# A token-mixing kernel whose first stage is written out without a loop

## The chip, the cores and the metric

The kernel runs on one core of one Trainium2 chip. Times are device microseconds (us), the median over runs. The engines are TensorE (PE, with its weight loads PEld), VectorE (DVE), ScalarE (ACT), GpSimd (POOL) and SyncE (SP), which issues DMAs only.

## What is computed

The input x is 16 images of 128 x 128 tokens with 128 channels, float32. Two layers follow each other, each added to its input:

```python
# conv layer, on v = layernorm over channels of x; 64 complex channels
fg = sigmoid(v @ Wf + bf + 2); ig = sigmoid(v @ Wi + bi); d = softplus(v @ Wd + bd) * 0.1
A, B = DFT of the zero-padded 7 x 7 taps; |A| scaled to 0.95 * sigmoid(|A|)
inp = d * ig * (B * v)                   # complex product
h = 0; 16 times: h = fg * (A * h) + inp  # a 2 x 2 matrix per token and channel
x = x + h
# ffn layer, on t = layernorm over channels of x, the tokens of an image in order
Wt = batchnorm(t @ W.T); y = 0
for each token in order: y = sigmoid(Wt[token] + y @ V.T)
x = x + y
```

The kernel does not step 16 times: it works out the powers of the 2 x 2 matrix from its trace and determinant.

## The kernel before

**Stage 1** does the conv layer in 128 rows r. A row is one line of 128 tokens of all 16 images, so a tile has 128 partitions (tokens) by 16 x 128 elements. `row(r, m)` is written once for each engine, and each engine has a program of its own; `m` is r modulo 10 and picks buffers (X has 5, others 2). The work is pipelined over five rows: in the body for r an engine does pieces of rows r, r-1, r-2, r-3 and r-4, in an order set by hand, and `on(r - k)` leaves out pieces of rows that don't exist. Semaphores count up over all of stage 1; a wait is always against a count worked out from r (`pe.wait_ge(xn0, r)`).

- TensorE turns the normalised tokens (ps_turn), multiplies by the gate weights (ps_gate, 12 groups of 4), adds pairs of buffers by a product with the identity (ps_add; L280, L286, L293 and L294, L300), and sums up a Gram matrix of layer 2 (ps_gram).
- VectorE has about 80 operations in a row. Its body begins with L732 (k_coef, of row r-3); L746 follows four operations later; L790 is the input vector's first product, which reads ps_add after L293 and L294; and the body ends with L890 (prod_b of row r-1).
- ScalarE normalises and applies the activations; its body begins with L513.
- GpSimd does four products and two powers of a row (L460 to L502), and issues the DMAs that add one buffer to another: L492 adds n_coef to det (KK += NN), and L300 on TensorE waits for it (`n2_added`).
- SyncE loads x and one row of the DFT table, and stores the sum x1 and its norms to DRAM.

What this case turns on is `rows(eng, row)`, L191 to L199, which runs a body for all rows. Rows 0 to 9 are emitted by Python as plain code with r a constant.
```python
with eng.Fori(1, ROWS // 10) as i:
    for m in range(10):
        row(10 * i + m, m)
```

**Stage 2** does the ffn layer by cutting the tokens of each image into 32 chunks that run side by side, with two warm-up blocks of 8 steps, 64 blocks, and a check of the chunks' starts that can call for another sweep. Its blocks run in a loop of their own, four to a pass (L977, 14 passes), inside two loops over sweeps (L990, L993). TensorE (L1139, L1167) and ScalarE (L1233) hand each step to each other; VectorE normalises ahead (L1297) and adds the result (L1310).

Of the kernel before, what the change touches and what calls it, by code (L numbers as in the profile page):

```python
# [26 lines left out]
def metaformer(nc, x, gate_w, gate_b, taps, dft, ident_in, ffn_w, ffn_v, gamma, beta, out):  # L27
    NB, ROWS, P, C = x.shape
# [16 lines left out]
    with ExitStack() as whole:  # L45
# [13 lines left out]
        with ExitStack() as ctx:  # L59
# [127 lines left out]
            LAST_DEPTH = 4  # L187
# [2 lines left out]

            def rows(eng, row):  # L191

                for r in range(1 * 10):
                    row(r, r % 10)
                with eng.Fori(1, ROWS // 10) as i:  # L195
                    for m in range(10):
                        row(10 * i + m, m)
                for r in range(ROWS // 10 * 10, ROWS + LAST_DEPTH):
                    row(r, r % 10)  # L199

            def fixed(r):
# [17 lines left out]
            def _(sp):  # L219
# [8 lines left out]
                def row(r, m):  # L228
# [11 lines left out]
                    if on(r - 4):  # L240
# [7 lines left out]
                        for i, src in enumerate((rstd2, nmr2)):  # L248
                            sp.dma_start(norm_rows[i, bass.ds((r - 4), 1)].rearrange("o w b -> w (o b)"), src[:, :]).then_inc(norm_stored, 16)

                rows(sp, row)
                sp.wait_ge(x1_stored, 16 * ROWS)
                sp.wait_ge(norm_stored, 32 * ROWS)

            @block.tensor
            def _(pe):
# [47 lines left out]
                def row(r, m):  # L304
# [134 lines left out]
                    if on(r - 2):  # L439
                        bank_free(ADD_READERS, 2, 11, r)  # L440
                        add_up(1, 1, PAS[(m - 2) % 2], PBuf).then_inc(ah_sums_2, 1)

                rows(pe, row)

            @block.gpsimd
            def _(pool):
# [3 lines left out]
                def row(r, m):  # L450
# [42 lines left out]
                    if on(r - 1):  # L493
# [8 lines left out]
                        TT(DT1[:, :, :], FPROD[:, :, :], coef[(m - 1) % 2][:, 3, :].unsqueeze(1).broadcast_to([P, NB, H]), ALU.mult)  # L502

                rows(pool, row)

            @block.scalar
# [908 lines left out]
```

## Time and profile before

| | |
|---|---|
| median of 3 runs | 7111.9 us (7096.74 to 7120.8) |
| profiled execution | 7111.34 us |
| its span, first to last instruction | 7109.3 us |
| instructions | 116781 |
| busy PE / DVE / ACT / POOL | 90% / 89% / 82% / 45% |
| mean granted TensorE clock | 0.973 |

How to read it: the busy shares are over both stages. Stage 1 takes about four fifths of the span (GpSimd is busy in 32 of 40 equal slices, and idle in stage 2). Register and branch instructions are not counted as busy; they appear under the sequencers' names (PEldq, DVEq, ACTq, POOLq, SPq) in the view of a source line. "issue" as the releaser of a wait means that nothing which the profile shows had to come first. Queue q0 holds the DMAs that GpSimd issues, q1 those of SyncE, and q8 and q14 bring instructions.

### The profile page before, as it was taken

The page shows a single profiled execution, that of the slowest core. Times are in us where ns is not written, and L with a number is a line of the kernel's source. Part 1 is how long each engine was busy: PE and PEld are TensorE (multiplying, and loading weights), DVE is VectorE, ACT ScalarE, POOL GpSimd, SP SyncE. Part 2 cuts the span into 40 slices and gives each one's busy share as a digit, 9 for nine tenths or more (in the row PEclk, how much of TensorE's full clock was granted, in tenths as well). Part 3 has the DMA queues.
Part 4 walks back from the last instruction along what each step waited for, and adds up shares of the span by engine and source line. Part 5 has one row for each costly group of instructions (what it writes and reads, how often), then busy time and mean ns, then how long its engine had stood idle before and what let it go on. Part 6 is the DMA issues. An engine that isn't in the chain of part 4 may idle for free. (4 is left out here: it accounts for less than half of the span.)

```text
span 7109.3 us, 116781 instructions
## 1 busy us (share of the span) xinstructions
PE 6409.4 (90%) x33294; PEld 4564.9 (64%) x33294; DVE 6336.0 (89%) x14185; ACT 5796.9 (82%) x11641; POOL 3193.4 (45%) x1925
## 2 busy tenths in 40 slices
PE   7999899898989989899898998988999689999998
PEld 5666566565655556566555665656566478888887
DVE  7999999999999999999999999999999756666664
ACT  8999899898989989899898998989999555555554
POOL 4555555555555555555555555555555300000000
PEclk9999999999999999999999999999999899999999
DMA  6888788787878878788788887878888668888887
GB/s 139 170 174 173 166 174 174 161 177 165 179 169 173 174 170 172 165 174 173 167 173 171 178 172 163 173 167 171 173 173 172 137 157 202 202 202 202 202 201 157
DMA packets 1067109, 1232.39 MB, mean 173 GB/s; under 512 B 86608, under 2 KB 902736, under 8 KB 1033808
## 3 DMA queue, kind: packets, MB, share of 16 engines
q0 software_dynamic: 165888, 671.16, 50.1%
q1 hardware_dynamic: 900688, 554.81, 29.7%
q8 instruction: 251, 4.11, 0.2%
q14 instruction: 282, 2.31, 0.1%
HBM read 284.13 MB, written 270.53 MB: 78 GB/s over the span
## 5 line engine op out<-in xcount | busy, mean ns | idle before, releaser
L280 PE MATMUL ps_add<-prod_a,ident 128*128 128x512 f32 x1024 | 600.5, 671 | 310.1 <-DVE prod_b L878 306.6
L1233 ACT ACTIVATE y_t<-ps_z,vec 128x256 f32<-128x256 f32 x1056 | 499.3, 473 | 456.9 <-PE ps_z L1167 456.9
L1310 DVE TENSOR_TENSOR out_half<-x_block,ps_out 128x512 f32<-128x512 f32 x512 | 351.2, 687 | 485.2 <-PE ps_out L1135 475.9
L1139 PE MATMUL ps_z<-ln_t,ws_t 128*128 128x256 f32 x2112 | 628.0, 379 | 1.4 <-ACT ln_t L1212 1.4
L1167 PE MATMUL ps_z<-y_t,v_t 128*128 128x256 f32 x2104 | 627.5, 380 | 0.0
L475 POOL TENSOR_TENSOR rstd_x<-var,minus_half 128x16 f32<-128x16 f32 x128 | 489.8, 3827 | 301.3 <-DVE var L727 301.3
L484 POOL TENSOR_TENSOR rstd_x<-var,minus_half 128x16 f32<-128x16 f32 x128 | 482.4, 3769 | 263.3 <-DVE var L727 263.3
L1297 DVE TENSOR_SCALAR ln_block<-x_block,norm 128x128 f32<-128x128 f32 x2112 | 578.0, 341 | 13.6 <-DMA x_block<-x_dram 9.3
L286 PE MATMUL ps_add<-xn,ident 128*128 128x512 f32 x1024 | 506.4, 618 | 88.7 <-DVE prod_a L746 56.8
L280 PE MATMUL ps_add<-prod_b,ident 128*128 128x512 f32 x1024 | 580.4, 651 | 0.0
L499 POOL TENSOR_TENSOR det<-forget 128x1024 f32<-128x1024 f32 x128 | 302.1, 2361 | 531.3 <-DVE k_coef L740 531.3
L293 PE MATMUL ps_add<-prod_a,ident 128*128 128x512 f32 x1024 | 524.8, 594 | 0.0
L294 PE MATMUL ps_add<-prod_b,ident 128*128 128x512 f32 x1024 | 523.8, 593 | 0.0
L633 ACT ACTIVATE ln_x<-x_row,nmr_x,rstd_x 128x128 f32<-128x128 f32 x1024 | 408.1, 481 | 71.3 <-DVE nmr_x L881 71.3
L280 PEld LDWEIGHTS ps_add<-prod_a,ident 128*128 128x128 f32 x1024 | 179.9, 210 | 438.8 <-issue 373.4
L1139 PEld LDWEIGHTS ps_z<-ln_t,ws_t 128*128 128x128 f32 x2112 | 401.1, 190 | 56.0 <-ACT ln_t L1212 1.8
L1212 ACT ACTIVATE ln_t<-ps_in 128x512 f32<-128x512 f32 x528 | 300.9, 596 | 148.4 <-PE ps_in L1126 140.6
L478 POOL TENSOR_TENSOR half<-half,det 128x1024 f32<-128x1024 f32 x128 | 307.1, 2400 | 225.6 <-ACT half L600 225.6
L651 ACT ACTIVATE ln_x<-x_row,nmr_x,rstd_x 128x128 f32<-128x128 f32 x1024 | 406.6, 483 | 0.0
L280 PEld LDWEIGHTS ps_add<-prod_b,ident 128*128 128x128 f32 x1024 | 214.8, 210 | 283.1 <-issue 283.1
L286 PEld LDWEIGHTS ps_add<-xn,ident 128*128 128x128 f32 x1024 | 187.7, 194 | 292.9 <-issue 189.2
L294 PEld LDWEIGHTS ps_add<-prod_b,ident 128*128 128x128 f32 x1024 | 194.8, 190 | 245.3 <-issue 245.3
(236 smaller groups left out, 19958.7 us busy)
## 6 DMA issues: line engine op xcount, KB each, us to landing
x_block<-x_dram SPq DMA_DIRECT2D x264, 512.0 KB, 5.9
x_row<-in_x_dram SPq DMA_DIRECT2D x256, 512.0 KB, 5.8
soft<-soft_relu POOLq DMA_DIRECT2D x128, 1024.0 KB, 7.2
x_row<-prod_a POOLq DMA_DIRECT2D x256, 512.0 KB, 5.3
x_row<-inp_vec POOLq DMA_DIRECT2D x256, 512.0 KB, 5.2
x_dram<-x_row SPq DMA_DIRECT2D x128, 1024.0 KB, 6.0
out_dram<-out_half SPq DMA_DIRECT2D x1024, 128.0 KB, 3.1
forget_sum<-forget POOLq DMA_DIRECT2D x128, 512.0 KB, 11.4
```

Source lines behind the costliest of these rows:

```text
L280: last = nc.tensor.matmul(psA[bank][:, :, :], ident[:, :], four(t, g), start=t is terms[0], stop=t is terms[-1])
L286: last = nc.tensor.matmul(psA[bank][:, :, :].rearrange("p a b -> p (a b)"), ident[:, :], halves(buf, h)[:, :, k * H:(k + 1) * H], start=k ...
L293: nc.tensor.matmul(out, ident[:, :], four(own, g), start=True, stop=False)
L294: return nc.tensor.matmul(out.rearrange("p b (k c) -> p b k c", k=2), ident[:, :], four(shared, g)[:, :, 0:H].unsqueeze(2).broadcast_to([P ...
L475: TT(rstd1[:, :], moment[0][5][:, :], minus_half[:, :], ALU.pow).then_inc(root1_ready, 1)
L484: TT(rstd2[:, :], moment[1][5][:, :], minus_half[:, :], ALU.pow).then_inc(root2_ready, 1)
L633: last = nc.scalar.activation(LNX[:, b, 0:C], X[(m - 3) % 5][:, b, :], ACT.Identity, bias=nmr2[:, b:b + 1], scale=rstd2[:, b:b + 1])
L651: last = nc.scalar.activation(LNX[:, b, 0:C], X[(m - 3) % 5][:, b, :], ACT.Identity, bias=nmr2[:, b:b + 1], scale=rstd2[:, b:b + 1])
L1139: nc.tensor.matmul(psZ[g][t % 2][:, 0:HALF], ws_t[:, :], LNT[n_slot % 2][:, chunks(g), t, :], start=True, stop=False)
L1167: nc.tensor.matmul(psZ[g][t % 2][:, 0:HALF], v_t[:, :], rhs, start=False, stop=True).then_inc(z_ready[g], 1)
L1233: nc.scalar.activation(Y[slot % 2][:, chunks(g), t, :], psZ[g][t % 2][:, 0:HALF].rearrange("p (j b) -> p j b", b=NB), ACT.Sigmoid, bias=ve ...
L1297: last = V.tensor_scalar(LN[slot % 2][:, j, :], XT[slot % 4][:, j, :], NORM[slot % 2][:, j:j + 1], NORM[slot % 2][:, TILES + j:TILES + j + ...
```

## The change

`rows` emits all 132 bodies as plain code with constant r. The bodies, their order, the buffers, the semaphores and the counts waited for are the same. `fixed(r)` is then true everywhere, so no register holds a row number. Every line behind the change moves up by five (L890 becomes L885).

```diff
             def rows(eng, row):
 
-                for r in range(1 * 10):
-                    row(r, r % 10)
-                with eng.Fori(1, ROWS // 10) as i:
-                    for m in range(10):
-                        row(10 * i + m, m)
-                for r in range(ROWS // 10 * 10, ROWS + LAST_DEPTH):
+                for r in range(ROWS + LAST_DEPTH):
                     row(r, r % 10)
```

## Rows read from the trace of the kernel before

**Rows 1.** The page: span; instruction queues: packets, MB, share of 16 engines

```profile
span 7109.3 us, 116781 instructions
...
q8 instruction: 251, 4.11, 0.2%
q14 instruction: 282, 2.31, 0.1%
```

**Rows 2.** Line L890: count, ns min/median/max, first and last start in us

```profile
L890 DVE TENSOR_TENSOR prod_b<-ps_add,coef x111: 682/684/686, 384.4 to 5192.8; 128x512 f32<-128x512 f32 x111
...
L890 DVE TENSOR_TENSOR prod_b<-ps_add,coef x9: 684/684/684, 5192.8 to 5535.3; 128x512 f32<-128x512 f32 x9
...
L890 DVE TENSOR_TENSOR prod_b<-ps_add,coef x7: 684/684/684, 5192.8 to 5449.1; 128x512 f32<-128x512 f32 x7
...
L890 DVE TENSOR_TENSOR prod_b<-ps_add,coef x7: 682/684/686, 126.1 to 384.4; 128x512 f32<-128x512 f32 x7
```

**Rows 3.** Straight rows: us; busy PE, PEld, DVE, ACT, POOL; clock, DMA

```profile
5192.80:5535.30 342.50, 311.17 (x1553) 207.39 (x1552) 338.92 (x722) 313.33 (x626) 201.17 (x121) 0.98 0.81 171
```

**Rows 4.** VectorE's waits in the looped part: total us, times, longest

```profile
DVE inp_vec L790 <- PE ps_add L294: 64.3, 77, 1.5
DVE k_coef L732 <- issue: 38.3, 8, 5.7
DVE prod_a L746 <- issue: 13.8, 9, 2.0
```

**Rows 5.** L195: TensorE's branches; VectorE at one edge; ScalarE's wait behind it

```profile
L195 PEldq COMPARE_BRANCH  x11: 83/6497/6740, 803.6 to 5181.7; - x11
...
L195 DVEq COMPARE_BRANCH  x1: 72/72/72, 813.9 to 813.9; - x1
L195 DVEq FUSED_REGOPS  x1: 92/92/92, 821.0 to 821.0; - x1
...
ACT in_gate L513 <- issue: 19.7, 10, 2.0
```

**Rows 6.** L890 across two edges, without one, and in the last pass

```profile
L890 DVE TENSOR_TENSOR prod_b<-ps_add,coef x2: 684/684/684, 814.7 to 866.2; 128x512 f32<-128x512 f32 x2
...
L890 DVE TENSOR_TENSOR prod_b<-ps_add,coef x2: 683/684/684, 2133.3 to 2178.4; 128x512 f32<-128x512 f32 x2
...
L890 DVE TENSOR_TENSOR prod_b<-ps_add,coef x2: 682/683/684, 866.2 to 908.9; 128x512 f32<-128x512 f32 x2
...
L890 DVE TENSOR_TENSOR prod_b<-ps_add,coef x9: 682/684/684, 4847.6 to 5192.8; 128x512 f32<-128x512 f32 x9
```

**Rows 7.** TensorE's code packets, 795 to 825 us and 880 to 910

```profile
q8 instruction: 4, 0.07, 0.9%
...
q8 instruction: 1, 0.02, 0.2%
```

**Rows 8.** TensorE in a 43.5 us row; packets there, and one row earlier

```profile
5457.91 1.10 PE L300 MATMUL ps_add<-k_coef,ident 128*128 128x512 f32 x2 [0.63 <-DMA det<-n_coef]
...
q8 instruction: 1, 0.02, 0.7%
...
q1 hardware_dynamic: 268, 0.02, 4.8%
```

**Rows 9.** TensorE's waits for the DMA at L300, whole run

```profile
PE ps_add L300 <- DMA det<-n_coef: 44.2, 51, 1.5
```

**Rows 10.** TensorE's code packets in 330 us of straight rows

```profile
q8 instruction: 12, 0.20, 0.2%
```

**Rows 11.** Stage 2's loop: TensorE's branch; all DMA queues of 1020 us

```profile
L977 PEldq COMPARE_BRANCH  x14: 76/208/248, 5901.6 to 6990.6; - x14
...
DMA packets 419038, 205.84 MB, mean 202 GB/s; under 512 B 17150, under 2 KB 419038, under 8 KB 419038
q1 hardware_dynamic: 419038, 205.84, 87.6%
```

**Rows 12.** One pass of stage 2's loop, columns as in Rows 3

```profile
5985.40:6069.10 83.70, 83.70 (x518) 74.56 (x517) 54.51 (x160) 46.81 (x100) 0.00 (x0) 1.00 0.88 202
```

## The prediction

> **What bounds the kernel now.** First the page: the profiled execution took 7111.34 us for a span of 7109.3 us, so 2.0 us lie around the span; the median of the three runs is 7111.9 us (7096.74 to 7120.8), 0.6 us above that execution, and I put sum and median on one scale [rows 1]. In stage 1 I take one instruction as a clock: L890, the last VectorE instruction of a row body. It stands once in each row from row 1 on. In a stretch of eight rows written out without the loop (starts 5192.8 to 5535.3 us, nine records) a row takes 342.5 / 8 = 42.81 us, and VectorE is busy 338.92 of the 342.5 us, 99% [rows 2, 3]. So VectorE bounds a row; TensorE (311 us), ScalarE (313 us) and GpSimd (201 us) have slack there. The whole looped part, from the L890 of row 9 to that of row 119, takes 5192.8 - 384.4 = 4808.4 us for 110 rows, 43.71 us a row [rows 2]. Something costs 0.9 us a row more than in the rows without the loop.
>
> **Where that lies.** The waits of VectorE in the looped part show it: 38.3 us in 8 times of up to 5.7 us at L732, the first VectorE instruction of a row body, released by "issue", by nothing that the profile knows; 13.8 us in 9 times at L746; and 64.3 us at L790 [rows 4]. Line 195 is the loop. Its branch on VectorE takes 72 ns, but the sequencer's first instruction behind it (FUSED_REGOPS, which steps the row registers) starts at 821.0 us where the branch started at 813.9: 7.1 us in which VectorE is given nothing new. TensorE's branch itself lasts 6.5 us in the median and 83 ns at the least, which I read as the one that falls through. ScalarE stands still up to 2.0 us without a releaser at its first line, L513, ten times [rows 5]. The row with that edge takes 866.2 - 814.7 = 51.5 us, the next one 42.7 [rows 6]. And around the edge queue q8 moves four packets in 30 us, against one in another 30 us of the same loop [rows 7]. This is an instruction queue with 16 KB a packet (4.11 MB / 251 [rows 1]), TensorE's as I read it: the code behind a taken branch is fetched anew.
>
> **The change part by part.**
>
> 1. *Ten taken branches go* (11 passes, so 10 jumps back, on each of five engines at once). TensorE's 6.5 us and GpSimd's and ScalarE's lie in slack or in VectorE's shadow; what counts is the row clock, which has all of it. Bound from the rows of the loop itself: the last pass, with no jump behind it, has 5192.8 - 4847.6 = 345.2 us for eight rows, 43.15 us a row [rows 6]; 110 rows at that pace are 4746.5 us, so the jumps cost at least 4808.4 - 4746.5 = 61.9 us, 6.2 us each. The two VectorE waits without a releaser, L732 and L746, sum to 38.3 + 13.8 = 52.1 us [rows 4]; the rest is what they set off.
>
> 2. *The clean rows get a little shorter.* A row costs either 42.7 or about 43.5 us. Six rows of the straight stretch take (5449.1 - 5192.8) / 6 = 42.72 us [rows 2]; the next costs 0.8 more. There TensorE waits 0.63 us at L300 for the DMA that adds n_coef to det, and in 8.1 us ahead of it q8 moves a packet; in the same 8.1 us one row earlier, the last of the six short ones, it has none (the instruction queues' rows are absent behind q1's) [rows 8]. VectorE then waits for TensorE at L790. TensorE waited so 51 times in stage 1, 0.87 us each [rows 9]. I take 4 us, half of that stretch, as the time in which a packet hurts. In the loop the page ends stand at the same places of each ten rows, and about four or five of ten are hit (43.15). In straight code they drift from row to row. 12 packets in 330 us of straight rows [rows 10] make one per 27.5 us, so a 4 us window is hit in 15% of rows: 42.72 + 0.15 x 0.8 = 42.84. Measured over all straight rows in steady state, (384.4 - 126.1) + (5535.3 - 5192.8) = 600.8 us for 14 rows [rows 2], it is 42.91. 110 rows: 4712 us by the first, 4720 by the second, a gain of 96 or 88 us including part 1. I take 90.
>
> By the Trainium skill ("Runtime: NRT & Kernel Launch", section "Instruction fetch mechanics") sequential fetching is nearly free, as an engine dispatches more slowly than the next page comes. By that every row would take 42.72 us. The trace shows it hidden in most rows and not in those where the packet meets the late DMA; the sum by it is the third case below.
>
> 3. *Register instructions go* (ALU_OP, FUSED_REGOPS, MOVE: semaphore counts and DRAM addresses worked out from the row). I cost them at nothing: they run on the sequencers beside the engines. Straight rows already have none, and their short row (42.72) is no shorter than the loop's (42.7) [rows 2, 6]. The cover is the time by which each sequencer runs ahead of its engine; were it gone, every looped row would be longer than every straight one.
>
> 4. *Semaphores, buffers, DMAs.* Waits on constants replace waits on registers, with equal values; DMAs go through the same two queues, q0 and q1, in straight rows [rows 8], and no instruction passes another. Nothing.
>
> 5. *Longer code.* 110 rows are fetched once each, in place of ten rows eleven times: the same volume, less what the jumps fetch anew. Starting up and the first ten rows are as before.
>
> 6. *Stage 2* keeps its own loop (L977), whose branch takes 208 ns on TensorE, and in 1020 us of it all 419038 packets are q1's, none is an instruction packet [rows 11]: its body stays in the engines' memories. It only moves to other addresses. Nothing.
>
> Sum: 7111.3 - 90 = 7021 us. Since that execution stands at the median, the forecast for the median is 7021 us too, 1.3% less. A difference of over 0.3% (21 us) is about what can be told from no change here.
>
> **The rivals.**
>
> - *Same pace as now's clean looped rows.* The fetches might hit the late DMA as often in straight code. Only the jumps go: 7111.3 - 61.9 = 7049 us. For it: 14 straight rows are few. Against: they average 42.91, and the fixed places come from the loop. 0.08.
> - *Fetching wholly hidden.* 110 x 42.72 = 4699.2, a gain of 109 us: 7002 us. For it: six such rows in succession. Against: the slower row behind them. 0.08. It is the page "Runtime: NRT & Kernel Launch" of the Trainium skill taken at its word.
> - *The jumps cost little or the change does less than it says.* If the wait at L732 were not the branch's, but a delay that the next row has to bear anyway, it would come back elsewhere, and the time would be 7111 us. For it: "issue" names no releaser, and the wait at L732 stands there 8 times for ten edges. Against: no straight row has such a wait. 0.03. "Advanced Engine Details and Errata" of the Trainium skill, section "Control Flow Timing", gives about 108 ns for a compare-and-branch; by that alone ten jumps would be worth 1 us. The trace has 83 ns for the one that falls through and 6.5 us for the taken ones, on TensorE [rows 5].
> - *Slower: stage 2's body no longer held.* The code before it grows, so that its loop starts elsewhere in a page. If TensorE and ScalarE had to fetch at each of its 13 jumps back, as in stage 1, that would cost up to 13 x (6.7 + 2.0) = 113 us, with the longest of either, where TensorE is busy all of a pass (83.70 of 83.70 us) [rows 5, 12]. Less the 90, 7134 us, slower by 0.3%. It decides once both engines refetch; TensorE alone, 87 us, would end at 7108. Against: per pass there are 1035 TensorE records (518 and 517) in stage 2, about 3880 in ten stage-1 rows (1553 and 1552 in eight) [rows 3, 12], so the held amount lies between, and a shift adds less than a page of 16 KB. 0.03.
>
> **How the numbers follow.** The forecast has 0.78. Its own range is 7021 plus or minus 15: 8 us from the two ways of part 2, and the spread of the runs before (24 us from lowest to highest), part of which I put down to the jumps themselves, which cost between 2.4 us (a row of 45.1) and 8.8 us each [rows 6]. Taking in most of the two neighbouring cases gives 6998 to 7050. Faster by over 0.3%: 0.78 + 0.08 + 0.08 = 0.94; within 0.3%: 0.03; slower: 0.03.
>
> **What would show each step.** Right: no 5 us wait "issue" at what is now L732 (five lines up in the changed kernel) and no row over 45 us in steady state; the row clock from row 9 to row 119 near 4718 us; about a fifth of the rows at 43.5 us, at drifting places; 20 to 35 fewer instruction packets of q8 (251 now) and well over 50 fewer of q14 (282 now) [rows 1]; stage 2, from its first warm-up to the end, as long as now. Wrong: waits of several us without a releaser in the middle of straight rows (fetching falls behind); a mean row over 43.1 us; instruction packets inside stage 2's loop.

## The result and the profile after

The changed kernel takes 7068.31 us (median of 5 runs, 7066.84 to 7069.87), the kernel before 7104.09 us (5 runs, 7096.74 to 7120.8): ratio 0.9945, 95% interval 0.9931 to 0.9960. That is faster by 0.55%, where 1.3% was forecast, and the time lies 18 us above the top of the forecast's range. The changed kernel's runs spread over 3 us, those of before over 24.

The page of the changed kernel: the span, and the instruction queues with packets, MB and share.

```profile
span 7067.3 us, 108350 instructions
...
q8 instruction: 217, 3.56, 0.2%
q14 instruction: 268, 2.20, 0.1%
```

Against [rows 1] there are 34 packets of q8 fewer, but only 14 of q14. Next the row clock (L885, before L890) in two windows (count, ns, first and last start), and the waits of VectorE in the rows that had been looped (total us, times, longest):

```profile
L885 DVE TENSOR_TENSOR prod_b<-ps_add,coef x111: 682/684/686, 385.8 to 5112.3; 128x512 f32<-128x512 f32 x111
...
L885 DVE TENSOR_TENSOR prod_b<-ps_add,coef x9: 682/684/684, 5112.3 to 5455.0; 128x512 f32<-128x512 f32 x9
```

```profile
DVE inp_vec L785 <- PE ps_add L289: 47.9, 77, 1.6
DVE prod_b L756 <- PE ps_add L281: 8.6, 46, 0.2
...
DVE half L734 <- issue: 0.3, 1, 0.3
```

110 rows take 5112.3 - 385.8 = 4726.5 us, where they took 4808.4 [rows 2]: stage 1 gained 81.9 us. The waits without a releaser are gone (38.3 + 13.8 us in [rows 4], 0.3 now). But the span is only 42.0 us shorter. Of the other 40, 38 are lost at the very end, in the closing passes of the outer loop over sweeps (L983, before L988; the inner one is L986, before L991, and L990 and L993 are the tests of the flag inside them). When the first sweep has left the flag at zero, each engine still makes the eight passes of the outer loop, without its body: read the flag (L984), branch over the body (L985), jump back (L983). Ahead of them stage 2 is as long as it was: from the row clock of row 119 to ScalarE's first branch of the closing passes it is 7093.4 - 5192.8 = 1900.6 us before and 7013.8 - 5112.3 = 1901.5 after. The branches of L983, changed kernel first, then the kernel before (L988), with ns min/median/max and first and last start:

```profile
L983 ACTq COMPARE_BRANCH  x8: 40/45/54, 7013.8 to 7067.0; - x8
...
L983 SPq COMPARE_BRANCH  x8: 40/45/45, 7020.3 to 7029.1; - x8
```

```profile
L988 ACTq COMPARE_BRANCH  x8: 40/45/50, 7093.4 to 7101.5; - x8
...
L988 SPq COMPARE_BRANCH  x8: 40/45/45, 7100.3 to 7109.0; - x8
```

Before, ScalarE's eight took 8.1 us and SyncE left last, at 7109.0. Now SyncE leaves at 7029.1, and ScalarE's take 53.2 us, to 7067.0: 7067.0 - 7029.1 = 37.9 us in which the other engines are done. One slow pass of ScalarE, and the packets of q14 in 40 us of them:

```profile
L984 ACTq SEQ_ASSERT  x1: 18/18/18, 7046.2 to 7046.2; - x1
...
L985 ACTq COMPARE_BRANCH  x1: 45/45/45, 7047.7 to 7047.7; - x1
...
L983 ACTq COMPARE_BRANCH  x4: 45/45/45, 7034.0 to 7059.0; - x4
```

```profile
q14 instruction: 25, 0.20, 1.8%
```

Between SEQ_ASSERT and the branch behind it, neighbours in the code, 1.5 us pass. A pass lasts (7059.0 - 7034.0) / 3 = 8.3 us, and 25 packets in 40 us are 5.2 a pass; counted from branch to branch, the first of the seven passes has 3 packets and each of the six others 5. In the kernel before, the window from 7097.5 us on has no packet of any queue:

```profile
DMA packets 0, 0.00 MB, mean 0 GB/s; under 512 B 0, under 2 KB 0, under 8 KB 0
```

Two questions are left: why ScalarE fetches in every closing pass, and which engine's jump had cost what in stage 1.

### The profile page after: what moved, and what is told of

The parts are those of the page before. It is cut to its first block and busy times, and to the rows that moved or that the text cites. A ratio compares the mean times of both kernels' runs of the same rounds, so it can differ in the third digit from the quotient of the medians.

```text
span 7067.3 us, 108350 instructions
## 1 busy us (share of the span) xinstructions
PE 6386.4 (90%) x33294; PEld 4559.0 (65%) x33294; DVE 6327.2 (90%) x14185; ACT 5798.9 (82%) x11641; POOL 3212.7 (45%) x1925
## 5 line engine op out<-in xcount | busy, mean ns | idle before, releaser
L281 PE MATMUL ps_add<-xn,ident 128*128 128x512 f32 x1024 | 487.5, 598 | 34.0 <-DVE prod_a L741 34.0
L455 POOL TENSOR_TENSOR trace<-forget_sum,coef 128x1024 f32<-128x1024 f32 x128 | 345.8, 2701 | 2.0 <-DMA forget_sum<-forget 2.0
```

The costliest lines, as they stand in the source:

```text
L281: last = nc.tensor.matmul(psA[bank][:, :, :].rearrange("p a b -> p (a b)"), ident[:, :], halves(buf, h)[:, :, k * H:(k + 1) * H], start=k ...
```

## The experiments

All are against the kernel before, run on the same chip; most medians are of four runs or more, that of pad16 of two. "Rows" is the time of rows 9 to 119 by the row clock, "slow rows" how many of the 109 intervals from row 10 on exceed 43.2 us (counted from the starts), "end" the last start of ScalarE's and of SyncE's branch of the outer loop over sweeps. Rows, slow rows and ends are read from one profiled execution of each kernel. That of the kernel before took 7111.3 us, 7 us above the median of its runs, so differences in these columns carry some us of scatter.

| kernel | jumps in stage 1 | rows | slow rows | end ACT / SP | median us | ratio, 95% |
|---|---|---|---|---|---|---|
| before | all five | 4808.4 | 57 | 7101.5 / 7109.0 | 7104.1 | |
| changed | none | 4726.5 | 26 | 7067.0 / 7029.1 | 7068.3 | 0.9945 (0.9931, 0.9960) |
| pad16 | none | 4721.9 | 23 | 7016.6 / 7024.2 | 7026.3 | 0.9887 (0.9868, 0.9907) |
| pad64 | none | 4724.2 | 25 | 7018.7 / 7025.3 | 7027.7 | 0.9896 (0.9880, 0.9913) |
| pad128 | none | 4723.7 | 25 | 7063.3 / 7026.0 | 7066.5 | 0.9951 (0.9934, 0.9967) |
| v_straight | all but VectorE | 4766.6 | 58 | 7059.6 / 7066.6 | 7067.9 | 0.9951 (0.9934, 0.9968) |
| pe_straight | all but TensorE | 4761.0 | 33 | 7058.8 / 7066.1 | 7066.5 | 0.9937 (0.9920, 0.9955) |
| pe_v_straight | ScalarE, GpSimd, SyncE | 4731.7 | 27 | 7026.3 / 7034.5 | 7037.6 | 0.9904 (0.9887, 0.9920) |
| v_loop | VectorE | 4749.0 | 31 | 7089.6 / 7053.1 | 7091.3 | 0.9985 (0.9975, 0.9994) |
| pe_loop | TensorE | 4755.5 | 56 | 7094.0 / 7057.9 | 7094.9 | 0.9982 (0.9972, 0.9992) |
| soft_half | all five | 4735.2 | 16 | 7026.5 / 7035.0 | 7025.8 | 0.9884 (0.9868, 0.9901) |
| before_swap | all five | 4722.7 | 16 | 7012.3 / 7021.2 | 7024.3 | 0.9888 (0.9868, 0.9908) |
| swap16 | none | 4705.2 | 6 | 6997.2 / 7005.0 | 7006.0 | 0.9857 (0.9841, 0.9874) |

### The place of the code: pad64, pad128, pad16

```diff
             @block.scalar
             def _(act):
+                for _ in range(64):
+                    act.sem_inc(padding, 1)
                 act.wait_ge(setup, SETUP_STEPS)
```

pad128 has 128 and pad16 has 16 in its place.

> The changed kernel with 64 semaphore increments ahead of ScalarE's stage 1, where ScalarE waits for the setup anyway. They move all later ScalarE code by 64 instructions, half of the 128 that an 8 KB packet of queue q14 holds (8192 bytes at 64 bytes an instruction). In the changed kernel's trace the eight closing passes over L983 take ScalarE 53 us (7013.8 to 7067.0), with an instruction packet every 1.6 us or so, and a pause between SEQ_ASSERT and COMPARE_BRANCH in each pass from the third on. Theory A (where a page of code ends within the loop head decides): the pauses go, ScalarE leaves by about 7025, SyncE is last, and the time falls by about 38 us to 7030. Rival B (the fetches belong to the longer program or to the distance between loop head and loop end, whatever the place): still 7068, with the same packets at the end. Rival C (noise of the end of a run): the tail differs from run to run; the profile shows it in between.

> The same with 128 increments, a whole packet of 128 instructions, so that the place of every ScalarE instruction within its page is that of the changed kernel again. Theory A: the slow closing passes are back, 7068 to 7071 us (the increments themselves are hidden behind the loads at the start). If any shift of the code cured it, 7030. Rival B: 7068 as well, but then with 64 increments too.

> The changed kernel with 16 increments ahead of ScalarE's stage 1. Theory A refined: what hurts is that the end of a page of 128 instructions falls inside the five instructions of the loop head (between SEQ_ASSERT and COMPARE_BRANCH), so that a closing pass needs five pages (25 packets in 40 us, 8.3 us a pass) where four are held. 16 instructions move the page end out of the head: closing passes of 1.2 us, time near 7029. Rival (head and end of the loop must be moved by a larger part of a page): 7068 again.

Theory A held three times (7030, 7068 to 7071 and 7029 us were expected). 64 increments make the kernel 41 us faster, 16 do so too, and 128, a full packet of ScalarE's code, bring the slow end back. The q14 packets of the runs are 268 changed, 269 with 128, 238 with 64 and 237 with 16. On the pages of the profile of pad128 and then of pad16:

```profile
q14 instruction: 269, 2.20, 0.1%
```

```profile
q14 instruction: 237, 1.94, 0.1%
```

So the place within a page of code decides (a page is what one packet brings, 128 instructions), not the program's length. It is not a shorter period either: with pages of 64 instructions, or of any number that divides 64, pad64 would have been slow too. That an instruction is 64 bytes, which makes 128 of an 8 KB packet, is from the Trainium skill ("Perfetto Trace Analysis", section "The 4-stage abstract model"); the period of 128 in these runs agrees. The reading that goes with it: with the page end inside the loop head, the head is on two pages, so that head, loop end and what is fetched ahead of each are five pages, against four otherwise, and five are more than ScalarE holds. The 5 packets in each of the six passes speak for it; how many pages are held was not measured by itself. The Trainium skill ("Runtime: NRT & Kernel Launch", section "Instruction fetch mechanics") gives most engines 32 KB, two blocks of 16 KB. Here q8 moves 16 KB a packet and q14 8 KB, and for the size of ScalarE's pages the measurement decides; that 32 KB would be four pages of 8 KB is an estimate from that page's figure, and no run here shows it.

### One engine's jumps at a time

Each engine's call of `rows` names whether it keeps the loop:

```diff
-            def rows(eng, row):
+            def rows(eng, row, loop):
+                if not loop:
+                    for r in range(ROWS + LAST_DEPTH):
+                        row(r, r % 10)
+                    return
...
-                rows(v, row)
+                rows(v, row, False)
```

> Only VectorE's stage 1 is written out; the four other engines keep their loop. Theory: VectorE bounds a row, and its own 7 us without instructions at a jump back is what the row clock pays; the others' stalls have slack. Then nearly all of stage 1's gain is had: rows 9 to 119 in 4740 us or less (4808.4 before, 4726.6 changed), and as ScalarE's code has not moved the end stays short: 7111 - 65 = 7046 or less. Rival: TensorE's stall of 6.5 us counts alone too, as VectorE waits for its sums within a few us: then at least half of the cost stays, rows 9 to 119 in 4770 or more, time 7075 or more.

> The reverse: all engines written out except VectorE, which keeps its loop. Theory (VectorE's own stall is the cost): rows 9 to 119 stay near 4790 to 4800, and the time is 7111 - 15 + 38 (ScalarE's slow closing passes, since its code is that of the changed kernel) = 7134, slower than before. Rival (the stalls of the other engines make up the row's loss): rows 9 to 119 in 4760 or less.

> Only TensorE's stage 1 is written out; VectorE, ScalarE, GpSimd and SyncE keep the loop. In the kernel before, VectorE's own gap behind its branch is 7 us at seven of ten jumps, where GpSimd had issued the 1 MB DMA of soft 1.1 to 2.2 us before the branch, and 2.9 us at the three where it was issued 0.3 us before; and it is 2.8 us at all ten with VectorE alone in the loop. Theory: TensorE's stall of 6.5 us makes VectorE late, and a late VectorE asks for its code behind that DMA. So without TensorE's jump all ten gaps of VectorE are 2.8 to 3.2 us, no row is over 46.5 us, rows 9 to 119 take 4750 to 4765, and the time is near 7060 (ScalarE's code unmoved, so a short end). Rival (VectorE's 7 us come from the DMA load alone, whoever else jumps): most gaps stay at 7 us, rows of 50 us and more, rows 9 to 119 over 4780.

> The reverse: TensorE alone keeps the loop. Theory: its 6.5 us per jump costs a row about 2.5 us, as with the four other engines in the loop (45.1 to 46.3), and its code pages meet the late DMA in the same rows of each ten again, as in the kernel before (57 of 109 rows over 43.2 us, 26 in the changed one). Rows 9 to 119: 4726 + 10 x 2.5 + 30 x 0.8 = 4775, at least 4760. Time 7117 with ScalarE's slow closing passes. Rival (ScalarE's and GpSimd's jumps made up the cost of that run): rows 9 to 119 near 4740.

> TensorE's and VectorE's stage 1 written out, ScalarE, GpSimd and SyncE in the loop. The two single ones took 42 and 48 us off rows 9 to 119 (4766.6 and 4760.9 against 4808.4). Theory: what is left of the loop then is ScalarE's 2.4 us per jump, which costs a row 2 us at the most: 4727 to 4745 us for rows 9 to 119, and since ScalarE's code has not moved, the end is short: 7026 to 7045 us. Rival (ScalarE's and GpSimd's jumps are what kept edges at 45 to 46 us in both single ones): 10 x 3 us over the changed kernel, 4755 or more, 7056 or more.

The theory of the first pair fell. v_straight came between theory and rival, near the rival (4766.6 us of rows, 4770 or more by the rival), and v_loop came out as its rival said (4749.0, where 4790 to 4800 was expected, and 7091 us, not 7134). Without VectorE's jumps 41.8 us go from the rows, without the four others' 59.4; together that is 101, where all give 81.9. So part of the price seems to need both VectorE's jump and another's; on these sums alone that would not be clear of the scatter. Which part, the branch of VectorE with the next instruction of its sequencer shows, first in the kernel before, then in pe_straight:

```profile
L195 DVEq COMPARE_BRANCH  x1: 63/63/63, 2131.1 to 2131.1; - x1
L195 DVEq FUSED_REGOPS  x1: 85/85/85, 2134.0 to 2134.0; - x1
```

```profile
L199 DVEq COMPARE_BRANCH  x1: 72/72/72, 813.7 to 813.7; - x1
L199 DVEq FUSED_REGOPS  x1: 92/92/92, 816.5 to 816.5; - x1
```

Here the gap is 2.9 and 2.8 us, not the 7.1 us of the edge in [rows 5]. In the kernel before, seven of the ten gaps are 6.3 to 7.1 us and three 2.9 to 3.2; in pe_straight, and in v_loop, all ten are 2.8 to 3.1. What differs is how long before the branch GpSimd issued its DMA of soft. The issues in the kernel before, at an edge with 7.1 us and at one with 2.9 us (start, us):

```profile
812.19 0.90 POOL L488 DMA_DIRECT2D soft<-soft_relu  x1
812.81 1.18 POOL L492 DMA_DIRECT2D det<-n_coef  x1
```

```profile
2130.78 0.89 POOL L488 DMA_DIRECT2D soft<-soft_relu  x1
2132.04 0.85 POOL L492 DMA_DIRECT2D det<-n_coef  x1 [0.37 <-issue]
```

VectorE's branch comes 1.7 us after that issue of 1 MB in the one (813.9) and 0.3 us in the other (2131.1). At all seven long gaps it comes 1.1 to 2.2 us after it, at the three short ones and at all ten of pe_straight and of v_loop 0.3. In the 5 us after the first, queue q0 takes 97.8% of the engines' time and no instruction packet starts; after the second one starts within 1.9 us:

```profile
q0 software_dynamic: 139, 0.97, 97.8%
q1 hardware_dynamic: 28, 0.00, 0.6%
```

```profile
q0 software_dynamic: 30, 0.25, 63.7%
q14 instruction: 1, 0.01, 1.8%
```

The reading is that TensorE's 6.5 us make VectorE late, and a late VectorE asks for its code behind 1 MB. The seven long gaps together are 27 us more than seven of 2.9 us. In the kernel before, TensorE's branch took 6.5 to 6.7 us at the seven edges where VectorE was late and 4.4 to 6.3 at the three others. pe_straight confirmed the gaps, at 4761.0 us of rows where 4750 to 4765 was expected. Five of its edge rows are longer than the bound of 46.5 us, up to 49.5. In the three of 49 us VectorE waits 0.8 to 0.9 us for ScalarE at L784 (L780 in the kernel before), and that operation then takes 4.0 to 4.1 us, not 1.2; what stretches it is open. It does so in two edge rows of the kernel before too (53.7 and 53.2 us, 4.2 and 3.5 us for it), in three of v_straight and in two each of pe_v_straight and soft_half, but in none of v_loop and pe_loop, where ScalarE has no jump, nor of before_swap.

With VectorE's jumps gone too (pe_v_straight) 4731.7 are left, and with all 4726.5. In this order the 81.9 us are 47.4 for TensorE's jumps, 29.3 for VectorE's, and 5.2 for the three others'. By the medians of the runs, each against the kernel before beside it, the three steps (the last to pad16, whose end is short) are 39, 28 and 12 us. The split depends on the order: with VectorE's jumps alone (v_loop) the rows cost 22.5 us more than in the changed kernel. pe_loop shows what TensorE's alone cost: 29 us, not the expected 49, and in another way than expected. Only three of its rows are over 44.5 us, but 56 are slow, 30 more than in the changed kernel; at 0.8 us each they make some 24 of the 29. So most of it is pages that meet the late DMA, not the jump.

That q8 is TensorE's is shown too: it has 251 packets in each kernel whose TensorE loops and 217 in each where it doesn't.

### The late DMA: soft_half, before_swap, swap16

soft_half has `halves(SP, 0), halves(RL, 0)` for `SP[:, :, :], RL[:, :, :]` in L488; the second half of soft lacks its addition, so it leaves out a part of the work. before_swap, and swap16 on top of pad16, exchange two blocks of GpSimd's row:

```diff
+                    if on(r - 2):
+                        pool.wait_ge(level2, 6 * (r - 2) + 4)
+                        pool.sem_inc(pool_step, 1)
+                        nc.gpsimd.dma_start(KK[:, :, :], NN[:, :, :], accum_op=ALU.add).then_inc(n2_added, 16)
                     if on(r - 1):
                         pool.wait_ge(soft_log, r)
                         pool.sem_inc(pool_step, 1)
                         nc.gpsimd.dma_start(SP[:, :, :], RL[:, :, :], accum_op=ALU.add).then_inc(soft_added, 16)
-                    if on(r - 2):
-                        pool.wait_ge(level2, 6 * (r - 2) + 4)
-                        pool.sem_inc(pool_step, 1)
-                        nc.gpsimd.dma_start(KK[:, :, :], NN[:, :, :], accum_op=ALU.add).then_inc(n2_added, 16)
```

> The kernel before, with only the first half of soft added by GpSimd's DMA: 512 KB in place of 1 MB. The second half of the addition is left out. Theory (VectorE's code packet queues behind that DMA): where VectorE comes late its gap falls from 7 us to about 5, and edges cost 1.5 to 2.5 us less each; rows 9 to 119 in 4780 to 4795, time 7085 to 7095. Rival (the gap has nothing to do with the DMA's size): gaps of 7 us as before.

> The kernel before, with the same two DMAs of GpSimd exchanged. Theory: the 57 rows over 43.2 us of the loop go down to the edges' (10 to 15), which is worth about 45 x 0.8 = 36 us; the edges themselves stay, or get worse by a us or so each, as VectorE's packet may still stand behind the 1 MB. Rows 9 to 119: 4765 to 4785; time 7068 to 7088. Rival (the page ends cost their 0.8 us through something else than this DMA): still 57 slow rows, 7105.

> The changed kernel with 16 increments ahead of ScalarE (as pad16, 7026 us) and, on GpSimd, the DMA that adds n_coef to det (512 KB, which TensorE waits for at its product L300) issued before the 1 MB DMA of soft instead of 0.6 us after it. In the changed kernel 17 of 17 rows with a TensorE code packet 3.2 to 7.2 us after the row's last VectorE instruction last over 43.2 us, and 83 of 91 others don't. Theory: the packet delays a DMA that is late because it stands behind the 1 MB. Ahead of it, it lands some us earlier, TensorE does not wait at all, and nearly all rows take 42.7: 110 x 42.72 = 4699 for rows 9 to 119, 7026 - 22 = 7004 us. Rival (soft, now 1 us later, holds up VectorE at L780 in its turn): rows as long or longer, 7026 or more.

In the changed kernel's trace 17 rows have a packet of q8 3.2 to 7.2 us after the row's L885, and all 17 are slow; of the 91 without one 8 are (rows over 44.6 us are left out, one here and ten in the kernel before). In the kernel before it is 43 of 43, and 4 of 56. That such a packet goes with a later landing of det, the issues of L492 show for the two rows of [rows 8], the short one first, then the slow one:

```profile
L492 POOL DMA_DIRECT2D det<-n_coef x1: 1179/1179/1179, 5404.5 to 5404.5; - x1
...
DMA to landing us min/median/max: 9.3/9.3/9.3
```

```profile
L492 POOL DMA_DIRECT2D det<-n_coef x1: 1181/1181/1181, 5447.2 to 5447.2; - x1
...
DMA to landing us min/median/max: 10.6/10.6/10.6
```

Over the looped rows of the kernel before, the 43 with a packet have a median of 10.6 us and the 56 without 9.2. With the order exchanged the DMA from issue to landing, in the median, and the waits of VectorE in swap16:

```profile
soft<-soft_relu POOLq DMA_DIRECT2D x128, 1024.0 KB, 9.2
...
det<-n_coef POOLq DMA_DIRECT2D x128, 512.0 KB, 4.7
```

```profile
DVE inp_vec L788 <- PE ps_add L290: 15.7, 55, 0.3
```

It was 9.4 us for det and 7.2 for soft before. TensorE does not wait for det any more. Against pad16, VectorE's wait behind it falls from 44.4 to 15.7 us and slow rows from 23 to 6, and the time is 7006.0 us, as expected (7004). Four rows of swap16 still have a packet at that place, and none of them is slow. This version beats both kernels. In the kernel with its loop the exchange is worth more than in the changed one, 80 us against 20, and more than expected (4722.7 us of rows where 4765 to 4785 was): besides the page ends it takes away the late VectorE's wait for 1 MB, and nine of ten gaps are 2.8 to 3.1 us. soft_half missed its range in the same direction: 4735.2 us of rows where 4780 to 4795 was expected, and 7025.8 us, not 7085 to 7095. Its gaps are 2.8 to 3.2 us at eight of ten. At the two others, where VectorE's branch comes 0.8 and 1.5 us after the issue of soft, they are 4.2 and 4.9, about the 5 that theory had behind 512 KB. What was not expected is that VectorE is rarely late and that slow rows fall from 57 to 16. For the slow rows det, with less ahead of it, lands earlier (6.7 us from issue to landing in the median, not 9.4); why VectorE is rarely late is not shown.

## Why the prediction was wrong, point by point

- *Stage 1 (parts 1 and 2 together)* was right in kind and nearly in size: a gain of 81.9 us where 88 to 96 was worked out. The mean row is 4726.5 / 110 = 42.97 us, not 42.84 to 42.91. 26 of 109 rows are slow, where "about a fifth" was said, and they drift as said: in the kernel before 51 of the 57 slow ones stand behind a row whose number ends in 2, 5, 7, 8 or 9, in the changed one they stand at changing places.
- *Part 1's account of the engines* was wrong although its sum held, as the row clock contains everything; that the size came out in spite of it was luck. TensorE's 6.5 us was put down as slack. Removing its jumps alone gave 47.4 of the 81.9 us. One way is the fixed places of its page ends, which part 2 had: slow rows fall from 57 to 33. The other was not seen: VectorE's late request for code behind a 1 MB DMA, seven gaps of 6.3 to 7.1 us in place of 2.8 to 3.1. The jumps' price was read from two edges as 2.4 to 8.8 us; the longest edge row is 53.7 us, 11 over a short one.
- *Part 3 (register instructions at nothing)*: nothing in the runs speaks against it. The short rows are 42.7 us as before.
- *Part 6 is the step that failed.* "It only moves to other addresses. Nothing." was judged by the inner loop L977, for 1020 us of stage 2. The closing passes over L988 were in no term, though every engine of stage 2 runs them and they end the span. There ScalarE's code moved so that its loop head lies across a page end, which cost 37.9 us; pad64 and pad16 took that away and pad128 brought it back. The slower rival had the mechanism, a loop that fetches anew because it starts elsewhere in a page, but at the wrong loop.
- *Rivals*: "same pace as now's clean looped rows" (7049 us) is the nearest in time and wrong in mechanism. "Fetching wholly hidden" (7002 us) fell with the 26 slow rows. "The jumps cost little" fell with v_straight and pe_straight, and with it the 108 ns that the Trainium skill ("Advanced Engine Details and Errata", section "Control Flow Timing") has for a compare-and-branch, as the price of a taken one here.
- *Packets*: q8 fell by 34 (20 to 35 expected). q14 fell by 14 where well over 50 was expected; 31 of the difference are the closing passes (268 against 237 in pad16), and the rest was overestimated.
- *The level*: the forecast started at 7111.3 us. More runs put the kernel before at 7104 to 7106. So 7 us of the gain forecast were the scatter of that one execution, whose 4808.4 us of rows the sum started from. They are missing from the gain, not from the time. With the closing passes cured (pad16) the time is 7026.3 us, 5 us from the forecast.

In sum: of 90 us forecast, 38 went to the closing passes, 8 were stage 1's overestimate, and 7 the level; some 37 are left, and the medians differ by 36. The time itself is 47 us above the forecast, which is the 38 and the 8.

## What to carry to other kernels

Unrolling a long loop buys more than its branch: ask of each engine what it fetches behind the jump, and which DMA that packet stands behind. It also moves all code behind it, so look at every later loop, the ones that do nothing included, and try a shift of the code by a few instructions before judging a change of under one per cent. And where an engine waits for a small DMA that is issued behind a large one, try the other order: on the kernel before, this exchange alone gave 1.1%, the unrolling alone 0.55%, and both with the shift of ScalarE's code 1.4%.

## What was not expected of the hardware

- A pass of seven instructions around a skipped body took 8.3 us on ScalarE with its head across a page end, and about 1.2 us (8.1 us for seven passes) without.
- A jump back over ten rows of code left VectorE without an instruction for 2.8 to 3.2 us where a 1 MB DMA had been issued 0.3 us earlier, and for 6.3 to 7.1 us where it had been issued 1.1 to 2.2 us earlier.
- Where one 16 KB instruction packet of about 1 us met a DMA of 512 KB that TensorE waits for, that DMA landed 1.4 us later and the row was some 0.8 us longer, in 43 of 43 and 17 of 17 rows.
